# Layer 1's side steps placed anew in the attention loop, and the token norm taken from the residual sum's moments

**Profiler page.** The page is one execution under the profiler, slowest core; times in us unless marked ns, Lnnn a source line. Parts: engine busy times, 40 slices in busy tenths (PEclk is TensorE's granted clock), DMA queues, the critical chain, the costliest instruction groups (busy, mean ns, idle before and its releaser), DMA issues. The chain is left out here.

```text
span 506.0 us, 9156 instructions
## 1 busy us (share of the span) xinstructions
PE 414.4 (82%) x2798; PEld 206.1 (41%) x2798; DVE 264.7 (52%) x949; ACT 319.3 (63%) x433; POOL 147.7 (29%) x217
## 2 busy tenths in 40 slices
PE   5998996154997998898899899799999997218970
PEld 4786774132232333333243234243343333116870
DVE  0476775655334575675665664665563263521460
ACT  2675662003797898788788789789889995012310
POOL 7010102102001042333323414414313343330685
PEclk9999999555898999999999999999999999557995
DMA  7591000039492592491393294195294000005740
GB/s 221 137 265 31 22 1 1 0 132 137 131 125 26 144 108 27 167 147 25 132 163 47 71 188 61 50 204 69 69 182 63 30 1 4 21 22 125 219 128 28
DMA packets 36333, 47.16 MB, mean 93 GB/s; under 512 B 6512, under 2 KB 26876, under 8 KB 35272
## 3 DMA queue, kind: packets, MB, share of 16 engines
q1 hardware_dynamic: 34248, 43.64, 42.7%
q0 software_dynamic: 2048, 3.07, 1.8%
HBM read 28.26 MB, written 20.02 MB: 95 GB/s over the span
## 5 line engine op out<-in xcount | busy, mean ns | idle before, releaser
L1481 ACT ACTIVATE probs<-unit 128x1024 f32<-128x1024 f32 x256 | 250.6, 1028 | 57.0 <-PE unit L850 40.2
L865 PE MATMUL pv<-probs,v 128*32 128x512 f32 x1024 | 138.6, 614 | 0.7 <-ACT probs L1481 0.5
L850 PE MATMUL unit<-stack_q,stack_k 34*128 34x512 f32 x512 | 97.7, 456 | 5.2 <-issue 4.9
L850 PEld LDWEIGHTS unit<-stack_q,stack_k 34*128 34x128 f32 x512 | 40.8, 189 | 59.2 <-ACT probs L1481 31.8
L1611 POOL DMA_INDIRECT dispatch<-rows,slot x32 | 32.4, 1013 | 41.0 <-DVE slot L1274 31.1
L865 PEld LDWEIGHTS pv<-probs,v 128*32 128x32 f32 x1024 | 20.2, 108 | 46.3 <-issue 32.6
L287 POOL TENSOR_SCALAR norm_f_eps<-norm_f_moments 128x4 f32<-128x4 f32 x8 | 1.8, 228 | 95.6 <-DVE norm_f_moments L281 95.6
L287 POOL TENSOR_SCALAR norm_b_eps<-norm_b_moments 128x4 f32<-128x4 f32 x8 | 1.8, 226 | 87.0 <-DVE norm_b_moments L281 87.0
L1003 DVE TENSOR_REDUCE neg_max<-unit 128x1 f32<-128x128 f32 (+3 forms) x32 | 15.6, 488 | 20.2 <-PE unit L596 19.7
L617 PE MATMUL unit<-probs,p0T 128*128 128x128 f32 x160 | 23.9, 280 | 0.1
L733 PE MATMUL misc<-x2T,w1T 128*128 128x512 f32 x30 | 17.7, 672 | 7.0 <-DVE parts_k L1121 6.3
(11 more groups left out here) (197 smaller groups left out, 673.1 us busy)
## 6 DMA issues: line engine op xcount, KB each, us to landing
stack_k<-parts_dram_k SPq DMA_DIRECT2D x28, 256.0 KB
stack_q<-parts_dram_q SPq DMA_DIRECT2D x28, 256.0 KB
parts_dram_k<-parts_k SPq DMA_DIRECT2D x8, 512.0 KB, 4.2
parts_dram_q<-parts_q SPq DMA_DIRECT2D x8, 512.0 KB, 3.2
dispatch<-empty_row SPq DMA_DIRECT2D x1, 2080.0 KB, 11.4
oT<-in_L_attn_x SPq DMA_DIRECT2D x8, 256.0 KB, 4.3
wi<-in_L_ffn_wi SPq DMA_DIRECT2D x8, 256.0 KB, 3.6
wo<-in_L_ffn_wo SPq DMA_DIRECT2D x8, 256.0 KB, 3.5
```

Source lines behind the costliest of these rows:

```text
L850: last = nc.tensor.matmul(unit_of(par, w)[:, i, :], stack_k[rows, par, q, mt * P:(mt + 1) * P], stack_q[rows, par, q, :], start=True, stop ...
L865: last = nc.tensor.matmul(pv[QUAD * j:QUAD * (j + 1), :], v1[:, par, mt, g * HPG + j, :], probs[:, (2 * v + j // 2) % 4, j % 2, :], start= ...
L1481: nc.scalar.activation(probs[:, w % 4, :, :], unit_of(par, w)[:], ACT.Exp).then_inc(exp1_done, 1)
```

**Old kernel.**

| | us |
|---|---|
| median of 3 runs | 509.88 |
| lowest, highest | 503.81, 516.34 |
| profiled execution | 508.01 (span 506.0) |

**Reference program.**

```python
x = _layernorm(x + L0_attn(x))      # causal attention, one head, tokens (8, 512, 128)
x = _layernorm(x + L0_ffn(x))       # int8 projection with one scale for all of x
x = _layernorm(x + L1_attn(x))      # 16 heads of 8, LoRA merged, bias bo
x = _layernorm(x + L1_ffn(x))       # routed to 8 experts
return x

def _layernorm(x, axis=-1, eps=1e-05):
    m = jnp.mean(x, axis=axis, keepdims=True)
    v = jnp.var(x, axis=axis, keepdims=True)
    return (x - m) / jnp.sqrt(v + eps)

# _L1_attn_ref (b = 8, n = 512 tokens of 128, 16 heads)
attn = jnp.einsum('bhnd,bhmd->bhnm', q, k) * SCALE
attn = jax.nn.softmax(attn, axis=-1)
out = jnp.einsum('bhnm,bhmd->bhnd', attn, v)
out = out.transpose(0, 2, 1, 3).reshape(b, n, c)
return _lora_linear(out, Wo, Ao, Bo, bias=bo)

# _L1_ffn_ref
tokens = inputs.reshape(-1, H)
residual = tokens
tokens = _layer_norm(tokens, ln_gamma, ln_beta)
logits = tokens.astype(jnp.float32) @ gate_weight.astype(jnp.float32).T
probs = jax.nn.softmax(logits, axis=-1)
top1 = jnp.argmax(logits, axis=-1)
...
weight = (weight * keep).astype(tokens.dtype)
dispatch = dispatch.at[top1, slot].add(tokens * keep[:, None])
h = jax.nn.gelu(jnp.einsum('ech,ehi->eci', dispatch, wi), approximate=False)
expert_out = jnp.einsum('eci,eih->ech', h, wo)
combined = weight[:, None] * expert_out[top1, slot]
out = (residual + combined).reshape(inputs.shape)
```

**Change tried.** Three things change together.

- TensorE's side steps are dealt anew to the slots: the transposition of x goes from slot 0 to 1, the second half of the attention output from 1 to 4, the transposition of the attention rows, the output projection, the bound's scores, the values and the transposition of the quantized rows each one slot later. ScalarE's two copies move with them, and three waits for the bank's readers are adapted.
- VectorE's list follows that order: the two splits and the bound's inputs of batch b+1 come first, `norm_attn` comes after the token rows, `default_rows` in the same batch rather than one later, `largest` after `norm_ffn`.
- The layer norm of the tokens, a norm of rows that are normed already, is no longer measured on them. With m and v, the moments of the residual sum y, the normed rows have mean 0 and variance v/(v + eps), so that the token norm is (y - m) times (v(1 + eps) + eps^2)^-1/2. VectorE computes three epsilon terms from the moments, GpSimd takes the power of each, and the token rows, the normed rows and the default rows are all written from `xbo`, which holds y. The statistics and moments of `norm_t` are gone.

```diff
--- before.py
+++ after.py
@@ -301,11 +301,12 @@
         norm_a = norm_state("norm_a")
         norm_f = norm_state("norm_f")
         norm_b = norm_state("norm_b")
-        norm_t = norm_state("norm_t")
         norm_e = [norm_state("norm_e0", CT)]
         norm_e.append({**norm_e[0], **{n: sb(f"norm_e1_{n}", norm_e[0][n].shape) for n in ("stats", "moments", "eps", "rstd")}})
-        rstd_d = sb("rstd_d", [P, NT])
-        eps_d = sb("eps_d", [P, NT])
+        attn_eps = {n: sb(f"eps_{n}", [P, NT]) for n in "tbd"}
+        attn_rstd = {n: sb(f"rstd_{n}", [P, NT]) for n in "tbd"}
+        attn_eps_done = {n: sem(f"eps_{n}_done") for n in "tbd"}
+        attn_rstd_done = {n: sem(f"rstd_{n}_done") for n in "tbd"}
 
 
         N_CONST = 14
@@ -359,8 +360,7 @@
             sem(n) for n in ("place_done", "place1_done", "rank_done", "over_done", "slot_done"))
         slot0_done = sem("slot0_done")
         rows_filled, dispatched = sem("rows_filled"), sem("dispatched")
-        eps_d_done, rstd_d_done, default_done, default_stored = (
-            sem(n) for n in ("eps_d_done", "rstd_d_done", "default_done", "default_stored"))
+        default_done, default_stored = sem("default_done"), sem("default_stored")
         wi_loaded, wo_loaded, tokens_loaded, rest_loaded = (
             [sem(f"{n}_loaded{par}") for par in range(2)] for n in ("wi", "wo", "tokens", "rest"))
         slotT_ready, slotT_copied, hidden_ready, gelu_done = (
@@ -726,9 +726,7 @@
 
             def project(b, n):
                 pe.wait_ge(x2T_copied, b + 1)
-                if n == 1 and not early(b, 2):
-                    pe.wait_ge(attn_done, HALVES * (b - 1))
-                elif n == 0 and not early(b, 1):
+                if n == 0 and not early(b, 1):
                     pe.wait_ge(part_done[1][1], b + 1)
                 nc.tensor.matmul(misc[:] if n else work(b, 1), w1T[:, n, :], x2T[:], start=True, stop=True).then_inc(qk_ready[n], 1)
 
@@ -760,15 +758,13 @@
                 elif near_last(b):
                     pe.wait_ge(place1_done, 2 * b)
                 else:
-                    pe.wait_ge(x2T_copied, b + 3)
+                    pe.wait_ge(part_done[0][1], b + 3)
                 pe.wait_ge(oT_copied, HALVES * b + half + 1)
                 for t in range(NT):
                     last = nc.tensor.transpose(misc[:, t * P:(t + 1) * P], oT[:, half, t * P:(t + 1) * P], ident[:])
                 last.then_inc(oN_ready, 1)
 
             def turn_attn(b):
-                if not near_last(b):
-                    pe.wait_ge(part_done[0][1], b + 3)
                 pe.wait_ge(attn_done, HALVES * (b + 1))
                 for t in range(NT):
                     last = nc.tensor.transpose(misc[:, t * P:(t + 1) * P], attn[:, t, :], ident[:])
@@ -890,23 +886,23 @@
             def between(b, par, v):
 
                 post, prep, ahead = not is_first(b), not is_last(b), not near_last(b)
-                if v == 0 and prep:
+                if v == 1 and prep:
                     turn_x2(b + 1, 1 - par)
-                elif v == 1 and post:
-                    turn_out(b - 1, HALVES - 1)
                 elif v == 2 and prep:
                     project(b + 1, 1)
                 elif v == 3 and prep:
                     project(b + 1, 0)
                 elif v == 4 and post:
+                    turn_out(b - 1, HALVES - 1)
+                elif v == 5 and post:
                     turn_attn(b - 1)
-                elif v == 5 and post:
+                elif v == 6 and post:
                     project_out(b - 1)
-                elif v == 6 and prep:
+                elif v == 7 and prep:
                     bound_scores(b + 1)
-                elif v == 7 and prep:
+                elif v == 8 and prep:
                     values(b + 1)
-                elif v == 8 and ahead:
+                elif v == 9 and ahead:
                     turn_xq(b + 2)
                 elif v == 10:
                     turn_out(b, 0)
@@ -1200,28 +1196,38 @@
                 dve.wait_ge(y1_done, b + 1)
                 y = row_view(xbo[:], P)
                 norm_measure(dve, norm_b, y, b + 1)
+                wait_apart(dve, norm_b["moments_done"], b + 1)
+                for n, factor, term in (("t", 1 + EPS, EPS * EPS), ("b", 1.0, EPS), ("d", 1 + EPS / 4, EPS * EPS / 4)):
+                    nc.vector.tensor_scalar(attn_eps[n][:], norm_b["moments"][:, :, 1], factor, term, ALU.mult, ALU.add) \
+                        .then_inc(attn_eps_done[n], 1)
+
+            def scaled_rows(dst, b, n):
+                y = row_view(xbo[:], P)
+                for t in range(NT):
+                    last = nc.vector.tensor_scalar(dst[:, t, :], y[:, t, :], norm_b["moments"][:, t, 0:1],
+                                                   attn_rstd[n][:, t:t + 1], ALU.subtract, ALU.mult)
+                return last
 
             def norm_attn(b):
-                norm_apply(dve, norm_b, xs_tiles(b), row_view(xbo[:], P), b + 1).then_inc(x3_done, 1)
-
-            def token_norm(b):
-                wait_apart(dve, x3_done, b + 1)
-                wait(dve, default_done, b)
-                norm_measure(dve, norm_t, xs_tiles(b), b + 1)
-
-            def tokens(b):
-
+                dve.wait_ge(attn_rstd_done["b"], b + 1)
+                scaled_rows(xs_tiles(b), b, "b").then_inc(x3_done, 1)
+
+            def center(b):
                 zt = row_view(z[:], P)
-                dve.wait_ge(norm_t["moments_done"], b + 1)
+                y = row_view(xbo[:], P)
                 for t in range(NT):
-                    last = nc.vector.scalar_tensor_tensor(zt[:, t, :], xs_tiles(b)[:, t, :], norm_t["moments"][:, t, 0:1],
+                    last = nc.vector.scalar_tensor_tensor(zt[:, t, :], y[:, t, :], norm_b["moments"][:, t, 0:1],
                                                           gamma_row[:], ALU.subtract, ALU.mult)
                 last.then_inc(z_done, 1)
-                dve.wait_ge(z_done, b + 1)
-                dve.wait_ge(norm_t["rstd_done"], b + 1)
+
+            def tokens(b):
+
+                zt = row_view(z[:], P)
+                wait_apart(dve, z_done, b + 1)
+                dve.wait_ge(attn_rstd_done["t"], b + 1)
                 wait(dve, dispatched, 16 * NT * b)
                 for t in range(NT):
-                    last = nc.vector.scalar_tensor_tensor(rows[:, t, 0:P], zt[:, t, :], norm_t["rstd"][:, t:t + 1], beta_row[:],
+                    last = nc.vector.scalar_tensor_tensor(rows[:, t, 0:P], zt[:, t, :], attn_rstd["t"][:, t:t + 1], beta_row[:],
                                                           ALU.mult, ALU.add)
                 last.then_inc(token_done, 1)
 
@@ -1275,12 +1281,9 @@
 
             def default_rows(b):
 
-                dve.wait_ge(rstd_d_done, b + 1)
+                dve.wait_ge(attn_rstd_done["d"], b + 1)
                 wait(dve, default_stored, 16 * b)
-                for t in range(NT):
-                    last = nc.vector.tensor_scalar(default[:, t, :], xs_tiles(b)[:, t, :], norm_t["moments"][:, t, 0:1],
-                                                   rstd_d[:, t:t + 1], ALU.subtract, ALU.mult)
-                last.then_inc(default_done, 1)
+                scaled_rows(default, b, "d").then_inc(default_done, 1)
 
             def layer1(b, par):
                 post, prep, ahead = not is_first(b), not is_last(b), not near_last(b)
@@ -1302,51 +1305,48 @@
                     finish_ffn(1, 1)
                     norm_ffn(1, 1)
                     largest(0, 0)
-                if post:
-                    normalize(b - 1, HALVES - 1)
-                if ahead:
-                    quantize(b + 2)
-                if not is_first(b) and not (isinstance(b, int) and b == 1):
-                    default_rows(b - 2)
                 if prep:
                     split(b + 1, 1)
                     split(b + 1, 0)
                     bound_inputs(b + 1)
                 if post:
+                    normalize(b - 1, HALVES - 1)
+                if ahead:
+                    quantize(b + 2)
+                if post:
                     finish_attn(b - 1)
                 if prep:
                     decide(b + 1, 1 - par)
-                if post:
-                    norm_attn(b - 1)
+                copy_half(b, 0)
                 if prep:
                     copy_values(b + 1, 1 - par)
-                copy_half(b, 0)
+                if post:
+                    center(b - 1)
                 if ahead:
                     copy_xqT(b + 2)
                 if post:
-                    token_norm(b - 1)
                     tokens(b - 1)
+                    norm_attn(b - 1)
                 normalize(b, 0)
                 if post:
+                    default_rows(b - 1)
                     choose(b - 1)
                 if ahead:
                     finish_ffn(b + 2, par)
                 if post:
                     weigh(b - 1)
-                if prep:
```

(44 more changed lines are left out.)

**Predicted.** TensorE and ScalarE, coupled through three score tiles, were taken as the bound, with TensorE's side steps waiting for VectorE. Loop 13.2 - 4.5, about 8.7 us, plus tail 4: 12.7 us less, from 509.88 to about 497 us, range 488 to 507.

**After the run.** Change in run time: -3.5%.

| | before | after |
|---|---|---|
| median us, measured side by side | 513.11 | 491.61 |
| lowest, highest | 503.81, 516.45 | 487.91, 492.80 |
| profiled execution's span | 506.0 | 489.7 |

The ratio after to before is 0.965, with a 95% interval from 0.960 to 0.970: the kernel is faster by 3.5%. Some executions of a kernel are over 1.5% slower than its fastest; the ratios here leave them out while the medians of all executions count them, so the two medians above alone would give 0.958. The forecast was 497 us, with a range from 488 to 507.

A forecast was written before the change was run, and what follows sets the result against it.

The forecast's parts named there:

- the one on the tail: Last batch's norm chain, moments to token rows: about 3 us instead of 6.9, so 4 us less.
- the new waits: Loop: short waits from turn_attn behind turn_out and three epsilons before the bound's maximum; 0.7 us a batch, 4.5 us in all.
- The wait for the split keys (6.3 us): TensorE in the loop: with VectorE's splits ahead of quantization and default rows, this 6.3 us loss should nearly vanish.
- The wait for x (5.9 us): TensorE in the loop: transposing x one slot later, over 2 us, exceeds its longest wait of 1.5; the 5.9 us go.
- The rival told with the prediction: Loop side steps wait on VectorE's list, losing 2.5 us a batch: about 511 us; chance of within 2% 0.37, slower 0.04.

**Why the prediction came out right, and where its reasons were wrong.**

The forecast was 497 us, 12.7 us less than before; measured were 491.61 against 513.11 us side by side, a ratio of 0.965 (0.960 to 0.970), and 16.3 us between the spans of the two traces. The direction held, and the time lies in the range of 488 to 507 us. Of its four steps the one on the tail held in full, two held in their effect but not in their reason, and one, the new waits, failed. That the two reasons were wrong did no harm is luck: the change happened to hold the right moves as well.

**The main cause.** The kernel became faster because two short hold-ups of VectorE disappeared from each batch of the loop, and because the last batch's norm chain got shorter. Of the 16.3 us between the two traces 11.8 lie in the loop and 3.8 behind its last attention. The loop ran at 39.3 us a batch and runs at 37.0. The kernel before with only two moves, GpSimd's bias addition placed later in its list and VectorE's `largest` behind the next batch's norm, ran at 36.8 us a batch and took 497.49 us against 509.26, a ratio of 0.976 (0.969 to 0.984). That is the whole of the loop's gain without any new slot or new algebra, and in the trace of the changed kernel the same two hold-ups are gone. The other 3.8 us are the shorter norm chain.

**The wait for the split keys (6.3 us) was to vanish by order. It vanished, but order was only the means.** The prediction blamed the quantization and default rows that stood ahead of the splits, and took 247.01 us as the time at which they were through. It overlooked that the quantization's second step took 2.08 us there and 0.43 in another batch. GpSimd's addition of 1.30 us, from 244.46 to 245.76, ran inside it, and the step ended 0.30 us after the addition. With that addition moved and VectorE's order left alone, the step took 0.43 us, the wait was gone, and a batch took 37.7 us instead of 39.3; the kernel took 503.55 us against 507.84 (ratio 0.990, 0.986 to 0.994). The changed kernel avoids the meeting because it begins to quantize 5.7 us after the addition has ended (246.19 against 240.46 us). The Trainium skill, SBUF — State Buffer, section "Who interferes with whom", says that VectorE in its two-port modes and GpSimd contend for one shared pair of ports, which the instruction that was issued first holds to its end while the other is blocked. The trace agrees in the length, 2.08 against 0.43 us, but not plainly in the order, since it records the VectorE step as starting 0.48 us before the addition.

**The wait for x (5.9 us) was to vanish by the later slot. It vanished, for another reason.** With the transposition of x put back into slot 0 of the changed kernel the wait was 1.0 us, not 5.9, a batch took 36.8 us, and the kernel 492.70 us (ratio 0.970, 0.965 to 0.976). What helped is `largest` behind `norm_ffn`: before, VectorE stood 1.06 us on a register load and a branch ahead of the routing steps and the norm. That move, added to the one on GpSimd, brought a batch from 37.7 to 36.8 us and the wait for x from 5.9 to 1.1 us.

**New waits of 4.5 us were to arise. This step failed.** The prediction expected them from the attention rows behind the bound's inputs, and from three epsilons ahead of the bound's maximum. None is seen: TensorE's waits of the changed kernel have in the loop neither of them, and the three epsilons took 0.22 us together where 0.6 was allowed. This term put the forecast of the loop at 8.7 us less (13.2 of old waits, less 4.5), where the trace has 11.8 us less (-0.8, -9.0, -2.3 and +0.3 by stretch), so that it should have been 1.4 us at most.

**The tail, 4 us less, was right.** From the end of the moments to the end of the token rows it took 6.95 us and takes 2.9; between ScalarE's last attnT and last tokT 12.86 us became 9.04. The kernel in the new order with the old token norm had 13.1 us in that last stretch.

**What the prediction did not see.** It priced the new token norm in the tail alone. Within the new order it is needed in the loop as well: with the old norm, the changed kernel took 520.3 us against 507.7 before, with 10.3 us of waiting for the attention rows in its trace and 38.6 us a batch instead of 37.0. The norm's work explains only a part of that time: 9 us came from one stretch at TensorE's lower clock, and 5 us from ahead of the loop. And the new place of the default rows is needed too. With the splits alone put ahead of the quantization and of the default rows, the kernel took 535.2 us against 507.7, since SyncE stores the default rows ahead of the next batch's parts, and TensorE waited 30.1 us for the inputs of its scores. With the default rows left ahead of the splits that wait was 2.2 us. So a part of the change, done alone, costs 5.4%, and the whole gains 3.5%.

**The rival told with the prediction**, 2.5 us of new waits in each batch, did not come. What comes nearest to it is the changed kernel with the old token norm, where 1.5 us a batch were lost in just that way.

What stays open is whether the later slots are worth anything: the two small moves reached 36.8 us a batch without them, the changed kernel 37.0 with them. Open is also why GpSimd's addition moved alone gained 4.3 us and not the 6.3 us of the wait that it removed.

**What to carry to other kernels.**

Before calling an engine's list late, compare each instruction in it with its own shortest duration in the trace; here a mean of 1422 ns for a step whose shortest was 426 was a collision with another engine, and moving that engine's work removed it without touching this engine's list. Before a step is moved in one engine's list, look who consumes its output in order: a store that waits for rows written late holds up every transfer behind it in SyncE's list. Where a norm follows a norm, its statistics follow from the first one's, which paid 4.0 us at the end of the last batch, where nothing else runs, and, in the new order, 1.6 us in each batch of the loop.

**What the runs showed of the hardware.**

- A VectorE instruction that reads and writes SBUF can be held for the whole of a GpSimd instruction: quantization 2.08 us instead of 0.43, default rows 2.69 instead of 1.10 for four, each time with GpSimd's 1.3 us addition inside. Of the four only one was lengthened, to 1.92 us, and it ended 0.09 us after the addition. A split that reads PSUM took its usual 0.69 us from 240.22 in the changed kernel while that addition ran until 240.46, so it was not held in the 0.24 us in which the two overlap.
- TensorE's granted clock fell to 0.50, which is 1.2 of 2.4 GHz, while TensorE stood idle for 4.8 us, until 285.67, in the kernel with the splits ahead of the default rows. From 286 to 288 us TensorE was busy all the time, still at 0.50:

```profile
core 0: us, PE busy (x) PEld busy (x) DVE busy (x) ACT busy (x) POOL busy (x), PEclk, DMA share, GB/s
281.00:286.00 5.00, 0.34 (x2) 0.29 (x2) 2.10 (x11) 0.03 (x1) 2.66 (x3) 0.75 0.17 37
286.00:288.00 2.00, 2.00 (x10) 0.71 (x12) 0.00 (x0) 1.42 (x2) 1.39 (x3) 0.50 0.16 49
```

  In the changed kernel with the old token norm it fell as well, and for 22 us, although TensorE's wait just before it was 1.60 us and it was busy 2.96 of 4 us from 340 to 344. This cost 9 us in one batch, 47.6 us instead of 38.6; why the clock fell and stayed low was not found.
